# A three-batch pipeline for the integer alignment stage of a gated transformer kernel

## The chip, the cores and the metric

The kernel runs on one NeuronCore of a Trainium2 chip. The metric is the device time of one execution in microseconds (us). A core has five engines that work through instruction queues of their own and wait for each other on semaphores: TensorE (PE, matmuls and transposes into PSUM), VectorE (DVE), ScalarE (ACT), GpSimd (POOL) and SyncE (SP, which here only issues DMAs). In the rows, PEld is TensorE's weight load, and SPq and ACTq are the queues in which SP and ACT issue DMAs.

## The reference, cut to what matters

The program computes eight residual layers on x of 16 batches, 128 rows, 256 features. The change touches the stage that does the end of layer 3 (the path of a time warp is already known by then) and all of layer 4, an int8 matmul:

```python
x = x + jnp.tanh(g_xattn[1]) * _L1_xattn_ref(ctx_1024, _layernorm(x))   # expanded = scatter-add of context rows along the path
x = x + jnp.tanh(g_ffn[1]) * _L1_ffn_ref(_layernorm(x), weight_q, weight_scale, bias)

def _xla_quantized_matmul(x2d, weight_q, weight_scale):
    amax = jnp.max(jnp.abs(x2d), axis=-1, keepdims=True)
    x_scale = jnp.maximum(amax, EPS) / 127.0
    x_q = jnp.clip(jnp.round(x2d / x_scale), -128, 127).astype(jnp.int8)
    acc = x_q @ weight_q.T
    return acc * x_scale * weight_scale[None, :]      # then + bias
```

## The kernel before, in words

`build` runs the layers as stages one after another, each a block in which every engine has its own program, and all engines meet at the end of a block. The stage of the change is `stage_align_int8` (from L1129). It comes behind `stage_warp`, which ends with the write of the path to HBM (L1082), and ahead of the attention stage `L2`. It goes over the 16 batches one at a time, with all 128 rows of a batch on the partitions, so every elementwise operation is 128x256. In this document `op(b)` is the operation for batch b.

For one batch the work is, in the order of its data:

- `e(b)`, L1247: TensorE multiplies the path matrix `p` by the context `c`, in f32, into `e_ps`.
- `xa(b)`, L1206: VectorE adds the gated product to `x`. Layer 3 is done with it.
- `statistics` (L198, L201 on VectorE), `inverse_root` (L205, L207 on GpSimd) and `normalize` (`xn(b)`, L213 on VectorE) make the layer norm.
- `amax` L1224, `scale` L1227, `inv` L1229, `shifted` L1231 (times inv, plus 1.5*2^23, which rounds) and `q` L1234 (minus that constant, upper clamp, bf16) quantize on VectorE.
- `T(b)`, L1254: two transposes on TensorE of the bf16 values into `t_ps`; `qT(b)`, L1213: VectorE copies them to SBUF with the lower clamp; `a(b)`, L1260: two bf16 matmuls with the weights into `a_ps`.
- `scaled(b)` L1215, `biased(b)` L1217 and `xo(b)` L1220 on VectorE apply scale, bias, gate and residual; SP stores `xo` (L1172).

There are two buffers for x, c, p, xo and xa, and one for `e_ps`, `t_ps`, `a_ps` and the rest. `in_two_phases` writes each engine's program as steps: step b does the main part of batch b and the front part of batch b+1. The order on each engine is exactly the written one, since every queue is in order. On TensorE step b is e(b+1), T(b), a(b); on VectorE it is xa(b+1), statistics(b+1), qT(b), scaled(b), biased(b), xo(b), xn(b+1), amax(b+1) and on to q(b+1). ScalarE has no computation in this stage: it issues the 23 weight loads of three later stages (L1943 to L2127).

Of the kernel before, what the change touches and what calls it, by code (L numbers as in the profile page):

```python
# [17 lines left out]
B = 16  # L18
S = 128
# [1109 lines left out]
def stage_align_int8(k, x_in, path, x_out, later_weights):  # L1129
# [4 lines left out]
    with ExitStack() as ctx:  # L1134
# [10 lines left out]
        identb = sb("identb", [128, 128], BF16)  # L1145
        ln = LayerNorm(k, ctx, "int8_ln")
        xa = sb("xa", [128, 2, D])
        amax, scale, inv = sb("amax", [128, 1]), sb("scale", [128, 1]), sb("inv", [128, 1])
        shifted, q = sb("shifted", [128, D]), sb("q", [128, D], BF16)
        qT = sb("qT", [128, DT, S], BF16)  # L1150
        scaled, biased = sb("scaled", [128, D]), sb("biased", [128, D])
        e_ps, t_ps, a_ps = ps("e_ps", [128, 512]), ps("t_ps", [128, 1024], BF16), ps("a_ps", [128, 512])
        in_loaded = [sem(f"in_loaded{u}") for u in range(2)]
        x_stored = [sem(f"x_stored{u}") for u in range(2)]
        weights_in, weights_cast, expanded, xa_ready, step_done, qT_ps, qT_ready, acc_done, out_step, xo_ready = map(sem, (
            "weights_in", "weights_cast", "expanded", "xa_ready", "step_done", "qT_ps", "qT_ready", "acc_done", "out_step", "xo_ready"))
        with nc.Block() as block:

            @block.sync
            def _(sp):  # L1160
                def load(n, v):
                    sp.dma_start(x[v][:, :], x_in[n]).then_inc(in_loaded[v], 16)
                    sp.dma_start(c[v][:, :], k.ins["ctx_1024"][n]).then_inc(in_loaded[v], 16)
                    sp.dma_start(p[v][:, :], path[:, bass.ds(n, 1), :].rearrange("i a j -> i (a j)")).then_inc(in_loaded[v], 16)

                def step(b, u, front=True, main=True):
                    if main:
                        if not isinstance(b, int) or b + 2 < B:
                            sp.wait_ge(xa_ready, after(b + 1))
                            load(b + 2, u)  # L1170
# [8 lines left out]
                in_two_phases(sp, step)  # L1179
                for u in range(2):  # L1180
                    sp.wait_ge(x_stored[u], after(16 * B // 2))

            @block.gpsimd
            def _(pool):
                k.prime(pool)
                pool.tensor_copy(identb[:, :], k.ident[:, :]).then_inc(weights_cast, 1)
                pool.wait_ge(weights_in, after(48))
                pool.tensor_copy(w[:, :, :], w8[:, :, :].bitcast(I8)).then_inc(weights_cast, 1)
                with pool.Fori(0, B) as b:
                    ln.inverse_root(pool, b)  # L1190

            @block.scalar
            def _(act):
                for w_later in later_weights:
                    w_later.load(act)

            @block.vector
            def _(dve):
                def step(b, u, front=True, main=True):
                    nu = 1 - u  # L1200
                    n = b + 1
                    if front:
# [7 lines left out]
                    if main:  # L1210
                        dve.wait_ge(qT_ps, after(b + 1))
                        dve.wait_ge(acc_done, after(b))
                        dve.tensor_scalar(qT[:, :, :], t_ps[:, 0:D].rearrange("p (t s) -> p t s", s=S), QMIN, None, ALU.max).then_inc(qT_ready, 1)  # L1213
                        dve.wait_ge(acc_done, after(b + 1))
                        dve.scalar_tensor_tensor(scaled[:, :], a_ps[:, 0:D], scale[:, :], w_scale[:, :], ALU.mult, ALU.mult).then_inc(out_step, 1)  # L1215
                        dve.wait_ge(out_step, after(b * 2 + 1))
                        dve.tensor_tensor(biased[:, :], scaled[:, :], bias[:, :], ALU.add).then_inc(out_step, 1)  # L1217
                        dve.wait_ge(out_step, after(b * 2 + 2))
                        dve.wait_ge(x_stored[u], stores(b, u))
                        dve.scalar_tensor_tensor(xo[u][:, :], biased[:, :], k.gates[:, 5:6], xa[:, u, :], ALU.mult, ALU.add).then_inc(xo_ready, 1)  # L1220
                    if front:
                        ln.normalize(dve, n, xa[:, nu, :])
                        dve.wait_ge(ln.xn_ready, after(n + 1))
                        dve.tensor_reduce(amax[:, :], ln.xn[:, :], AX.X, ALU.max, apply_absolute_value=True).then_inc(step_done, 1)  # L1224
                        dve.wait_ge(step_done, after(n * 5 + 1))
                        dve.wait_ge(out_step, after(n * 2))
                        dve.tensor_scalar(scale[:, :], amax[:, :], QEPS, 1.0 / QMAX, ALU.max, ALU.mult).then_inc(step_done, 1)  # L1227
                        dve.wait_ge(step_done, after(n * 5 + 2))
                        dve.reciprocal(inv[:, :], scale[:, :]).then_inc(step_done, 1)  # L1229
# [4 lines left out]
                        dve.tensor_scalar(q[:, :], shifted[:, :], -ROUND, QMAX, ALU.add, ALU.min).then_inc(step_done, 1)  # L1234
                        if not main:
                            dve.wait_ge(weights_in, after(48))

                in_two_phases(dve, step)

            @block.tensor  # L1240
            def _(pe):
                def step(b, u, front=True, main=True):
                    nu = 1 - u
                    if front:
# [3 lines left out]
                        if not main:  # L1248
                            pe.wait_ge(weights_cast, after(2))
                    if main:  # L1250
                        pe.wait_ge(step_done, after(b * 5 + 5))
                        pe.wait_ge(qT_ready, after(b))
# [3 lines left out]
                    if main:  # L1256
                        pe.wait_ge(qT_ready, after(b + 1))
                        pe.wait_ge(out_step, after(b * 2))
# [4 lines left out]
                in_two_phases(pe, step)  # L1263
# [1224 lines left out]
```

## Time and profile before

| What | us |
|---|---|
| Median of 3 runs | 2017.14 (2012.15 to 2019.18) |
| The profiled execution, its own time | 2025.68 |
| Span of its trace | 2023.8 |
| int8 stage: first e(0) to last xo(15), at 1004.95 to 1102.18 | 97.2 |
| VectorE busy, 1060 to 1080 | 14.85 of 20 |
| TensorE busy, 1060 to 1080 | 7.89 of 20 |
| Granted TensorE clock in the stage | 0.50 of full |

The stage is 4.8% of the span. The trace gives for every instruction its start, its duration, and, in square brackets, how long its engine was idle before it and what released it. For an in-order engine the distance between the starts of two neighbours is the price of the first, with the handover to the second; a step's length is the sum of these distances.

### The profile page before, as it was taken

The page shows a single profiled execution, that of the slowest core. Times are in us where ns is not written, and L with a number is a line of the kernel's source. Part 1 is how long each engine was busy: PE and PEld are TensorE (multiplying, and loading weights), DVE is VectorE, ACT ScalarE, POOL GpSimd, SP SyncE. Part 2 cuts the span into 40 slices and gives each one's busy share as a digit, 9 for nine tenths or more (in the row PEclk, how much of TensorE's full clock was granted, in tenths as well). Part 3 has the DMA queues.
Part 4 walks back from the last instruction along what each step waited for, and adds up shares of the span by engine and source line. Part 5 has one row for each costly group of instructions (what it writes and reads, how often), then busy time and mean ns, then how long its engine had stood idle before and what let it go on. Part 6 is the DMA issues. An engine that isn't in the chain of part 4 may idle for free. (4 is left out here: it accounts for less than half of the span.)

```text
span 2023.8 us, 32390 instructions
## 1 busy us (share of the span) xinstructions
PE 1415.0 (70%) x9677; PEld 1190.1 (59%) x9677; DVE 1244.7 (62%) x3152; ACT 575.9 (28%) x1634; POOL 335.4 (17%) x474
## 2 busy tenths in 40 slices
PE   4659999999999660000034666666769899959998
PEld 2338888888888550000011455555658699948887
DVE  5866767676767476956676455444644366655555
ACT  2322121212121130000000344444535377723322
POOL 4740000000000010000011223222321011132221
PEclk9679999999999855555555677777879899979999
DMA  5532121212121242032342344444422111100000
GB/s 179 178 116 48 27 52 27 52 27 52 27 52 27 69 125 34 0 63 42 90 146 72 96 118 112 122 114 122 114 66 72 51 45 52 42 16 17 21 21 16
DMA packets 176316, 137.64 MB, mean 68 GB/s; under 512 B 16818, under 2 KB 170243, under 8 KB 173892
## 3 DMA queue, kind: packets, MB, share of 16 engines
q1 hardware_dynamic: 158864, 119.75, 22.7%
q10 hardware_dynamic: 17396, 17.23, 3.0%
q8 instruction: 25, 0.41, 0.1%
q14 instruction: 31, 0.25, 0.0%
HBM read 100.87 MB, written 36.06 MB: 68 GB/s over the span
## 5 line engine op out<-in xcount | busy, mean ns | idle before, releaser
L704 DVE TENSOR_TENSOR moa_oe<-moa_mask,moa_ogT 128x1024 fp32r<-128x1024 bf16 x128 | 155.4, 1224 | 36.9 <-PE moa_k_ps L93 33.8
L91 PE MATMUL moa_k_ps<-moa_w_out_hi,moa_oe 128*128 128x256 f32 x512 | 150.8, 294 | 13.5 <-DVE moa_oe L704 13.5
L1126 PE MATMUL warp_t_ps<-ident,warp_entry 128*128 128x128 f32 x1 | 0.5, 475 | 221.2 <-DVE warpb_hit L1109 221.2
L1831 PE MATMUL L_r_ps<-ident,L_prob 128*128 128x128 f32 x512 | 81.1, 295 | 101.8 <-ACT L_prob L1659 101.7
L1841 PE MATMUL L_b_ps<-L_v,L_pT 128*128 128x128 f32 x1024 | 145.8, 307 | 1.4 <-DVE L_xo L1527 0.8
L1841 PEld LDWEIGHTS L_b_ps<-L_v,L_pT 128*128 128x128 f32 x1024 | 140.6, 222 | 6.8 <-issue 6.8
L92 PE MATMUL moa_k_ps<-moa_w_out_lo,moa_oe 128*128 128x256 f32 x512 | 144.3, 282 | 0.0
L93 PE MATMUL moa_k_ps<-moa_w_out_hi,moa_oe 128*128 128x256 f32 x512 | 144.1, 281 | 0.0
L1126 PEld LDWEIGHTS warp_t_ps<-ident,warp_entry 128*128 128x128 f32 x1 | 0.2, 182 | 221.5 <-DVE warpb_hit L1109 221.5
L1831 PEld LDWEIGHTS L_r_ps<-ident,L_prob 128*128 128x128 f32 x512 | 63.6, 150 | 110.8 <-ACT L_prob L1659 105.8
L1659 ACT ACTIVATE L_prob<-L_att,L_nmax 128x128 f32<-128x128 f32 x256 | 81.4, 395 | 115.2 <-DVE L_nmax L1555 115.2
L91 PEld LDWEIGHTS moa_k_ps<-moa_w_out_hi,moa_oe 128*128 128x128 f32 x512 | 97.4, 190 | 22.3 <-issue 16.9
L1670 ACT ACTIVATE L_xnT<-L_b_ps 128x256 f32<-128x256 f32 x16 | 6.0, 377 | 351.9 <-PE L_b_ps L1763 351.9
L671 DVE COPY_PREDICATED moa_v_sel<-moa_onehot,moa_y_ps 128x512 f32<-128x512 int32 x112 | 82.2, 734 | 37.1 <-DVE moa_v_sel L671 29.8
L1468 POOL TENSOR_TENSOR L_att<-L_masked,L_mask_add 128x512 f32<-128x512 f32 x64 | 81.4, 1271 | 129.1 <-DVE L_masked L1549 129.1
L91 PE MATMUL moa_y_ps<-moa_w_value_hi,moa_xnT_hi 128*128 128x512 f32 x256 | 102.2, 399 | 0.0
L93 PE MATMUL moa_y_ps<-moa_w_value_hi,moa_xnT_lo 128*128 128x512 f32 x256 | 100.7, 393 | 0.0
L92 PE MATMUL moa_y_ps<-moa_w_value_lo,moa_xnT_hi 128*128 128x512 f32 x256 | 100.5, 393 | 0.0
L92 PEld LDWEIGHTS moa_k_ps<-moa_w_out_lo,moa_oe 128*128 128x128 f32 x512 | 97.7, 191 | 0.0
L93 PEld LDWEIGHTS moa_k_ps<-moa_w_out_hi,moa_oe 128*128 128x128 f32 x512 | 97.5, 190 | 0.0
L198 DVE BATCH_NORM_STATS2 L_ln_stats<-L_x 128x6 f32<-128x256 f32 x32 | 13.5, 422 | 128.2 <-DMA L_x<-x_after 128.2
L1659 ACT ACTIVATE L_prob<-L_s_ps,L_nmax 128x128 f32<-128x128 f32 x256 | 73.7, 385 | 13.6 <-DVE L_nmax L1604 11.3
(334 smaller groups left out, 3776.9 us busy)
## 6 DMA issues: line engine op xcount, KB each, us to landing
bounce<-L_rel SPq DMA_DIRECT2D x64, 258.0 KB, 4.5
moa_mask<-chosen SPq DMA_DIRECT2D x32, 512.0 KB, 5.8
L_shifted<-bounce SPq DMA_DIRECT2D x64, 256.0 KB, 3.7
ret_staged_values<-in_w_value_dram ACTq DMA_DIRECT2D x8, 512.0 KB, 3.8
ret_staged_outputs<-in_w_out_dram ACTq DMA_DIRECT2D x8, 512.0 KB, 3.9
ret_cT<-in_ctxT_pairs_dram SPq DMA_DIRECT2D x16, 256.0 KB, 2.8
L_x<-x_after SPq DMA_DIRECT2D x32, 128.0 KB, 2.3
L_cT<-in_ctxT_pairs_dram SPq DMA_DIRECT2D x32, 128.0 KB, 2.4
```

What stands on the lines that cost most here:

```text
L91: pe.matmul(out, x_hi, w_hi, start=first, stop=False)
L92: pe.matmul(out, x_hi, w_lo, start=False, stop=False)
L93: return pe.matmul(out, x_lo, w_hi, start=False, stop=last)
L198: dve.bn_stats(self.stats[:, :], x).then_inc(self.stats_ready, 1)
L671: dve.copy_predicated(v_sel[:, :, :], onehot[:, e, :].bitcast(I32).unsqueeze(2).to_broadcast([128, MH, MD]), y_ps[e % 2][:, :, :].rearrang ...
L704: dve.tensor_tensor(oe[e % 2][:, :, :, :].rearrange("p a m s -> p a (m s)"), mask[:, e, :, :].rearrange("p m s -> p (m s)").unsqueeze(1).t ...
L1126: pe.transpose(t_ps[:, 0:128], entry[:, :], k.ident[:, :]).then_inc(entry_T, 1)
L1468: pool.tensor_tensor(att[:, heads, :], masked[:, heads, :], mask_add[:, :].unsqueeze(1).to_broadcast([128, 4, S]), ALU.add).then_inc(added, 1)
L1659: last = act.activation(prob[:, h, :], source(h), ACT.Exp, bias=nmax[:, h:h + 1])
L1670: act.activation(xnT[:, :, :], xT_at.rearrange("p (t s) -> p t s", s=S), ACT.Copy).then_inc(xT_ready, 1)
L1831: last = pe.transpose(r_ps[g % 2][:, j, :], prob[:, 4 * g + j, :], k.ident[:, :])
L1841: last = pe.matmul(outputs[:, h // HALF, first:first + WIDE], pT[:, 4 * g + j, :], v[:, u, h // HALF, first:first + WIDE], start=True, sto ...
```

## The change

All edits are in `stage_align_int8`.

- The engines' programs are written with `in_three_phases`, a helper that is already there: step b has the part `ahead` (batch b+2: load, e, xa, statistics), `front` (batch b+1: normalize, quantize, transpose, matmul) and `middle` (batch b: output).
- The gate is multiplied into the weight scale and into the bias once, ahead of the loop (L1262, L1263 of the changed file). The output is then `scaled` with the gated weight scale, on VectorE, and `xo = scaled + xab` on GpSimd (L1200), where `xab = xa + gated_bias` was made on GpSimd too (L1204).
- VectorE's last quantizing step clamps on both sides and keeps the rounding constant, in f32 (`clipped`, L1259). The transposes (L1279) are f32. The copy `qT` out of PSUM is now an activation on ScalarE that takes the constant off (L1220), written behind the loads of the later weights in ScalarE's queue.

```diff
             @block.scalar
                 for w_later in later_weights:
                     w_later.load(act)
+                act.wait_ge(setup, after(3))
+                def step(b, u, ahead=True, front=True, middle=True, tail=True):
+                    if front:
+                        act.wait_ge(qT_ps, after(b + 2))
+                        act.wait_ge(acc_done, after(b + 1))
+                        act.activation(qT[:, :, :], t_ps[:, 0:D].rearrange("p (t s) -> p t s", s=S), ACT.Identity,
+                                       bias=minus_round[:, :]).then_inc(qT_ready, 1)
...
             @block.gpsimd
-                with pool.Fori(0, B) as b:
-                    ln.inverse_root(pool, b)
+                    if ahead:
+                        ln.inverse_root(pool, b + 2)
+                    if middle:
+                        pool.wait_ge(xab_ready, after(b + 1))
+                        pool.wait_ge(scaled_ready, after(b + 1))
+                        pool.wait_ge(x_stored[u], stores(b, u))
+                        pool.tensor_tensor(xo[u][:, :], scaled[:, u, :], xab[:, u, :], ALU.add).then_inc(xo_ready, 1)
+                    if ahead:
+                        pool.wait_ge(xa_ready, after(b + 3))
+                        pool.wait_ge(xo_ready, after(b + 1))
+                        pool.tensor_tensor(xab[:, u, :], xa[:, u, :], gated_bias[:, :], ALU.add).then_inc(xab_ready, 1)
...
             @block.tensor
-                    if front:
-                        pe.wait_ge(in_loaded[nu], loads(b + 1, nu, 3))
-                        pe.wait_ge(xa_ready, after(b + 1))
-                        pe.matmul(e_ps[:, 0:D], p[nu][:, :], c[nu][:, :], start=True, stop=True).then_inc(expanded, 1)
+                    if ahead:
+                        pe.wait_ge(in_loaded[u], loads(b + 2, u, 3))
+                        pe.wait_ge(xa_ready, after(b + 2))
+                        pe.matmul(e_ps[:, 0:D], p[u][:, :], c[u][:, :], start=True, stop=True).then_inc(expanded, 1)
-                            last = pe.transpose(t_ps[:, 128 * t:128 * t + 128], q[:, 128 * t:128 * t + 128], identb[:, :])
+                            last = pe.transpose(t_ps[:, 128 * t:128 * t + 128], clipped[:, 128 * t:128 * t + 128], k.ident[:, :])
...
             @block.vector
+                    if front:
+                        ln.normalize(dve, n, xa[:, nu, :])
+                    if ahead:
+                        dve.scalar_tensor_tensor(xa[:, u, :], e_ps[:, 0:D], k.gates[:, 1:2], x[u][:, :],
...
+                        dve.tensor_scalar(clipped[:, :], shifted[:, :], ROUND + QMIN, ROUND + QMAX, ALU.max, ALU.min).then_inc(step_done, 1)
```

The order in which the engines work is part of the change. TensorE, second step of the loop body, before. The names: `int_e_ps` is e, `int_t_ps` is T, `int_a_ps` is a; ISA and REGISTER_ALU rows are waits and their arithmetic.

```order
L1247 MATMUL int_e_ps<-int_c,int_p 128x256 [waits int8_xa_ready]
L1251 ISA
L1254 MATMUL int_t_ps<-int_identb,int_q 128x128 [waits int8_qT_ready,int8_step_done]
L1254 MATMUL int_t_ps<-int_identb,int_q 128x128
L1258 ISA [waits int8_qT_ready]
L1260 MATMUL int_a_ps<-int_w,int_qT 128x256 [waits int8_out_step]
L1260 MATMUL int_a_ps<-int_w,int_qT 128x256
```

The same place after:

```order
L1274 MATMUL int_e_ps<-int_c,int_p 128x256 [waits int8_xa_ready]
L1276 ISA
L1279 MATMUL int_t_ps<-ident,int_clipped 128x128 [waits int8_qT_ready,int8_step_done]
L1279 MATMUL int_t_ps<-ident,int_clipped 128x128
L1284 MATMUL int_a_ps<-int_w,int_qT 128x256 [waits int8_scaled_ready,int8_qT_ready]
L1284 MATMUL int_a_ps<-int_w,int_qT 128x256
```

The rows stand in the same order; the batches in them moved. Before, a step is e(b+1), T(b), a(b); after, it is e(b+2), T(b+1), a(b+1). In both the e of a batch stands directly behind the a of the batch two ahead of it.

VectorE, first step of the loop body, before, from xa(b+1) to amax(b+1):

```order
L1206 SCALAR_TENSOR_TENSOR int_xa<-int_e_ps,gates,int_x 128x256 [waits int8_xo_ready]
L198 BN_STATS int_ln_stats<-int_xa 128x6 [waits int8_xa_ready]
L200 MEMSET int_ln_pace 128x1 [waits int8_ln_stats]
L201 BN_AGGR int_ln_mv<-int_ln_stats 128x2
L1211 REGISTER_ALU
L1213 TENSOR_SCALAR int_qT<-int_t_ps 128x256 [waits int8_acc_done,int8_qT_ps]
L1215 SCALAR_TENSOR_TENSOR int_scaled<-int_a_ps,int_scale,int_w_scale 128x256 [waits int8_acc_done]
...
L1220 SCALAR_TENSOR_TENSOR int_xo<-int_biased,gates,int_xa 128x256 [waits int8_x_stored0]
L213 TENSOR_SCALAR int_ln_xn<-int_xa,int_ln_mv,int_ln_rstd 128x256 [waits int8_ln_rstd]
L1224 TENSOR_REDUCE int_amax<-int_ln_xn 128x1 [waits int8_ln_xn]
```

The whole of a VectorE step after, here step 0, which has no loop arithmetic in it:

```order
L213 TENSOR_SCALAR int_ln_xn<-int_xa,int_ln_mv,int_ln_rstd 128x256 [waits int8_ln_rstd]
L1236 SCALAR_TENSOR_TENSOR int_xa<-int_e_ps,gates,int_x 128x256 [waits int8_xab_ready,int8_expanded,int8_in_loaded0]
L1240 TENSOR_REDUCE int_amax<-int_ln_xn 128x1 [waits int8_ln_xn]
L198 BN_STATS int_ln_stats<-int_xa 128x6 [waits int8_xa_ready]
L200 MEMSET int_ln_pace 128x1 [waits int8_ln_stats]
L201 BN_AGGR int_ln_mv<-int_ln_stats 128x2
L1246 TENSOR_SCALAR int_scale<-int_amax 128x1 [waits int8_step_done]
L1250 SCALAR_TENSOR_TENSOR int_scaled<-int_a_ps,int_scale,int_scaled_weight 128x256 [waits int8_xo_ready,int8_acc_done]
L1254 RECIPROCAL int_inv<-int_scale 128x1 [waits int8_step_done]
L1256 TENSOR_SCALAR int_shifted<-int_ln_xn,int_inv 128x256 [waits int8_step_done]
L1259 TENSOR_SCALAR int_clipped<-int_shifted 128x256 [waits int8_qT_ps,int8_step_done]
```

Three of the thirteen operations left VectorE. The wait on `expanded`, which is for e(b+2), now stands behind xn(b+1), directly after clipped(b) of the step before and ahead of all quantizing work of batch b+1; before, xa(b+1) waited for e(b+1).

## Rows read from the trace of the kernel before

**Rows 1.** Windows: busy time by engine, then PEclk, DMA share, GB/s.
```profile
720.00:740.00 20.00, 13.14 (x53) 10.74 (x52) 15.71 (x58) 7.21 (x29) 3.69 (x10) 0.50 0.42 117
1060.00:1080.00 20.00, 7.89 (x22) 2.93 (x22) 14.85 (x48) 0.00 (x0) 2.95 (x8) 0.50 0.23 72
```

**Rows 2.** Timeline, one steady step: start, duration, engine, line; idle before in brackets.
```profile
1059.05 0.48 DVE L1206 SCALAR_TENSOR_TENSOR int_xa<-int_e_ps,gates,int_x 128x256 f32<-128x256 f32 x1 [0.29 <-issue]
...
1060.04 0.18 DVE L201 BATCH_NORM_AGGREGATE int_ln_mv<-int_ln_stats 128x2 f32<-128x6 f32 x1
...
1060.20 0.29 DVE L1213 TENSOR_SCALAR int_qT<-int_t_ps 128x256 bf16<-128x256 bf16 x1
...
1060.56 0.55 POOL L207 TENSOR_TENSOR int_ln_rstd<-int_ln_ve,minus_half 128x1 f32<-128x1 f32 x1
...
1060.62 0.61 PE L1260 MATMUL int_a_ps<-int_w,int_qT 128*128 128x256 bf16 x2 [1.35 <-DVE int_qT L1213]
...
1061.02 1.16 PE L1247 MATMUL int_e_ps<-int_c,int_p 128*128 128x256 f32 x2
1061.27 0.48 DVE L1215 SCALAR_TENSOR_TENSOR int_scaled<-int_a_ps,int_scale,int_w_scale 128x256 f32<-128x256 f32 x1 [0.78 <-PE int_a_ps L1260]
1061.79 0.42 DVE L1217 TENSOR_TENSOR int_biased<-int_scaled,int_bias 128x256 f32<-128x256 f32 x1
...
1062.74 0.41 DVE L213 TENSOR_SCALAR int_ln_xn<-int_xa,int_ln_mv,int_ln_rstd 128x256 f32<-128x256 f32 x1
...
1063.19 0.42 DVE L1224 TENSOR_REDUCE int_amax<-int_ln_xn 128x1 f32<-128x256 f32 x1
...
1063.74 0.15 DVE L1227 TENSOR_SCALAR int_scale<-int_amax 128x1 f32<-128x1 f32 x1
...
1064.13 0.35 DVE L1231 TENSOR_SCALAR int_shifted<-int_ln_xn,int_inv 128x256 f32<-128x256 f32 x1
1064.51 0.29 DVE L1234 TENSOR_SCALAR int_q<-int_shifted 128x256 bf16<-128x256 f32 x1
...
1064.79 0.48 DVE L1206 SCALAR_TENSOR_TENSOR int_xa<-int_e_ps,gates,int_x 128x256 f32<-128x256 f32 x1
...
1064.87 0.40 PE L1254 MATMUL int_t_ps<-int_identb,int_q 128*128 128x128 bf16 x2 [2.68 <-DVE int_q L1234]
```

**Rows 3.** Timeline: e(1), xa(1), xa(2) and ScalarE's last weight load; then xa(15), xo(15).
```profile
1009.75 1.22 PE L1247 MATMUL int_e_ps<-int_c,int_p 128*128 128x256 f32 x2 [3.58 <-DMA int_p<-path]
...
1011.09 0.48 DVE L1206 SCALAR_TENSOR_TENSOR int_xa<-int_e_ps,gates,int_x 128x256 f32<-128x256 f32 x1 [0.58 <-PE int_e_ps L1247]
...
1016.83 0.48 DVE L1206 SCALAR_TENSOR_TENSOR int_xa<-int_e_ps,gates,int_x 128x256 f32<-128x256 f32 x1
...
1017.58 1.52 ACTq L2127 DMA_DIRECT2D mix_w_down<-n_L_ffn_shared_down_dram  x1
...
1093.85 0.48 DVE L1206 SCALAR_TENSOR_TENSOR int_xa<-int_e_ps,gates,int_x 128x256 f32<-128x256 f32 x1
...
1101.70 0.48 DVE L1220 SCALAR_TENSOR_TENSOR int_xo<-int_biased,gates,int_xa 128x256 f32<-128x256 f32 x1
```

**Rows 4.** Timeline of other stages: two f32 transposes with their reader, an activation from PSUM.
```profile
1502.39 0.69 PE L2065 MATMUL lr_t_ps<-ident,lr_ln_xn 128*128 128x128 f32 x2 [0.85 <-DVE lr_ln_xn L213]
...
1503.11 0.42 DVE L2026 COPY lr_xnT<-lr_t_ps 128x256 f32<-128x256 f32 x1 [0.59 <-PE lr_t_ps L2065]
...
707.07 0.37 ACT L964 ACTIVATE dist_y2T<-dist_t_ps 128x256 f32<-128x256 f32 x1
```

**Rows 5.** Timeline of the retention stage: GpSimd and VectorE side by side.
```profile
59.81 1.27 POOL L320 TENSOR_TENSOR ret_k_parts<-ret_cT,ret_k_rot 128x512 f32<-128x512 f32 x1
59.95 1.28 DVE L213 TENSOR_SCALAR ret_ln_xn<-ret_x,ret_ln_mv,ret_ln_rstd 128x256 f32<-128x256 f32 x1 [1.00 <-POOL ret_ln_rstd L207]
...
61.15 0.40 DVE L376 TENSOR_SCALAR ret_xs<-ret_x,ret_ln_mv,ret_ln_rstd 128x256 f32<-128x256 f32 x1
61.25 0.89 POOL L324 TENSOR_TENSOR ret_kT<-ret_k_parts 128x256 f32<-128x256 f32 x1 [0.17 <-POOL ret_k_parts L320]
```

**Rows 6.** One line of the kernel, durations in ns, minimum, median, maximum: a 128x256 GpSimd addition.
```profile
L1462 POOL TENSOR_TENSOR L_res<-L_res,L_gbo x32: 724/728/781, 1148.2 to 1770.2; 128x256 f32<-128x256 f32 x32
```

More of the change, by code:

```diff
@@ L1164, in load @@
                     sp.dma_start(p[v][:, :], path[:, bass.ds(n, 1), :].rearrange("i a j -> i (a j)")).then_inc(in_loaded[v], 16)
[L1166 to L1170, printed above, removed]
+                def step(b, u, ahead=True, front=True, middle=True, tail=True):
+                    if ahead and (not isinstance(b, int) or -2 < b < B - 3):
+                        sp.wait_ge(xa_ready, after(b + 2))
+                        load(b + 3, 1 - u)
+                    if middle:
                         sp.wait_ge(xo_ready, after(b + 1))
@@ L1178, in _ @@
                 load(1, 1)
-                in_two_phases(sp, step)
+                in_three_phases(sp, step)
                 for u in range(2):
@@ L1210, in step @@
[L1210 to L1220, printed above, removed]
+                        ln.normalize(dve, n, xa[:, nu, :])
@@ L1221, in step @@
+                    if ahead:
+                        dve.wait_ge(in_loaded[u], loads(b + 2, u, 3))
+                        dve.wait_ge(expanded, after(b + 3))
+                        dve.wait_ge(xab_ready, after(b + 1))
+                        dve.scalar_tensor_tensor(xa[:, u, :], e_ps[:, 0:D], k.gates[:, 1:2], x[u][:, :],
+                                                 ALU.mult, ALU.add).then_inc(xa_ready, 1)
                     if front:
-                        ln.normalize(dve, n, xa[:, nu, :])
@@ L1227, in step @@
-                        dve.tensor_scalar(scale[:, :], amax[:, :], QEPS, 1.0 / QMAX, ALU.max, ALU.mult).then_inc(step_done, 1)
+                        dve.tensor_scalar(scale[:, nu:nu + 1], amax[:, :], QEPS, 1.0 / QMAX, ALU.max, ALU.mult).then_inc(step_done, 1)
+                    if middle:
+                        dve.wait_ge(acc_done, after(b + 1))
+                        dve.wait_ge(xo_ready, after(b - 1))
+                        dve.scalar_tensor_tensor(scaled[:, u, :], a_ps[:, 0:D], scale[:, u:u + 1], scaled_weight[:, :],
+                                                 ALU.mult, ALU.mult).then_inc(scaled_ready, 1)
@@ L1228, in step @@
+                    if front:
                         dve.wait_ge(step_done, after(n * 5 + 2))
-                        dve.reciprocal(inv[:, :], scale[:, :]).then_inc(step_done, 1)
+                        dve.reciprocal(inv[:, :], scale[:, nu:nu + 1]).then_inc(step_done, 1)
                         dve.wait_ge(step_done, after(n * 5 + 3))
@@ L1233, in step @@
                         dve.wait_ge(qT_ps, after(n))
[L1234 to L1238, printed above, removed]
+                        dve.tensor_scalar(clipped[:, :], shifted[:, :], ROUND + QMIN, ROUND + QMAX, ALU.max, ALU.min).then_inc(step_done, 1)
+                dve.wait_ge(weights_in, after(48))
@@ L1240, in _, with step @@
+                dve.tensor_scalar(scaled_weight[:, :], w_scale[:, :], k.gates[:, 5:6], None, ALU.mult).then_inc(setup, 1)
+                dve.tensor_scalar(gated_bias[:, :], bias[:, :], k.gates[:, 5:6], None, ALU.mult).then_inc(setup, 1)
+                step(-2, 0, front=False, middle=False, tail=False)
+                in_three_phases(dve, step)
             @block.tensor
             def _(pe):
-                def step(b, u, front=True, main=True):
+                def step(b, u, ahead=True, front=True, middle=True, tail=True):
@@ L1261, in step @@
                         last.then_inc(acc_done, 1)
-                in_two_phases(pe, step)
+                step(-2, 0, front=False, middle=False, tail=False)
+                pe.wait_ge(weights_cast, after(1))
+                in_three_phases(pe, step)
 def sinusoid_reversed_T():
```

50 lines of the change are left out of this document (26 added, 24 removed).

## The prediction

> **What bounds the kernel now.** The change touches one stage, so I read the windows for how full its engines are, then the timeline of one steady step, then the two ends of the stage. In the stage VectorE is busy 14.85 of 20 us and TensorE 7.89 of 20, at the lower of TensorE's two clock levels [rows 1]. The steady step shows why VectorE is not at 100%: its distances from start to start leave no idle time but 0.78 us ahead of scaled(b), where it waits for the matmuls a(b), and 0.29 us ahead of xa in every other step; the rest of the gap is handover [rows 2]. VectorE's queue is the bound. From xa(2) at 1016.83 to xa(15) at 1093.85 are 13 steps of (1093.85 - 1016.83)/13 = 5.92 us, and from xa(15) to the end of xo(15) another 8.33 [rows 3]. Loads, stores and TensorE lie beside this. The reader should see one more thing: e(b+1) starts 0.40 us behind a(b-1) [rows 2], since it stands behind it in TensorE's queue, but VectorE then still has scaled to q of that step to do, 3.5 us (1061.27 to 1064.79), so xa finds it ready.
>
> **The change part by part.** *What VectorE loses.* qT (0.29), the wait of 0.78, and biased with xo (1061.79 to 1062.74, 0.95) make 0.29 + 0.78 + 0.95 = 2.02 us a step [rows 2]. Were VectorE's queue still the bound, a step would be 5.92 - 2.02 = 3.90 us, or 3.7 by the distances alone. clipped replaces q; its output is f32 where q's was bf16. I take q's 0.29, as shifted with f32 out and a scalar pointer is 0.35 [rows 2]: at most 0.06 more.
>
> *What takes its place.* In the new order xa(b+2) stands directly behind clipped(b) and xn(b+1), and waits for e(b+2), which stands on TensorE behind a(b). a(b) needs qT(b), that needs T(b), and that needs clipped(b). So each step holds one closed loop through three engines with nothing else to hide it: clipped(b), T(b), qT(b), a(b), e(b+2), xa(b+2), and on VectorE to clipped(b+1). Nothing in the data ties e(b+2) to a(b); only the queue does. Its legs, start to start:
>
> - clipped to T: 1064.51 to 1064.87, 0.36 [rows 2].
> - T to qT: two f32 transposes take 0.69 and their reader starts 0.72 after them [rows 4], where the bf16 ones took 0.40 [rows 2].
> - qT to a: the activation of this shape takes 0.37 [rows 4], and from qT's end to a were 1060.62 - 1060.49 = 0.13 [rows 2]: 0.50.
> - a to e: 0.40 [rows 2]. The loop's arithmetic in TensorE's queue may add some tenths in one step of two; left to the range.
> - e to xa: 1009.75 to 1011.09, 1.34 [rows 3].
> - Sum: 0.36 + 0.72 + 0.50 + 0.40 + 1.34 = 3.32. Under it VectorE does only clipped and xn (0.73) and then idles about 2.6.
> - xa to clipped on VectorE, by the distances of [rows 2]: xa and bn_stats 0.99, aggregate 0.16, amax 0.55, scale with inv 0.39, scaled 0.52, shifted 0.38: 2.99.
>
> A step is 3.32 + 2.99 = 6.31 us, against 5.92: the stage's step is longer though VectorE has a third less to do.
>
> *GpSimd beside VectorE.* GpSimd gets two 128x256 additions a step, 0.73 each [rows 6], with the layer norm's two operations some 2.5 us in 6.3, so it is no bound by itself. xab and xn have slack under VectorE's 2.6 us of idling. But in the retention stage a VectorE tensor_scalar of 0.41 took 1.28 when it started 0.14 behind a GpSimd tensor_tensor, ending 0.15 behind that one's end; the other way round GpSimd's 0.73 became 0.89 behind a tensor_scalar [rows 5]. The new xo(b) meets shifted and clipped, two such tensor_scalars. rstd ends 1.07 behind the start of the aggregate (1060.04 to 1061.11 [rows 2]); in the new step that is 2.6 us after xa, and shifted starts 2.6 after xa too. So xo(b) starts just after shifted, is held to shifted's end, and then stands ahead of clipped, which waits for shifted's semaphore. I take it that clipped ends 0.14 behind the addition: about 0.40 us later. Ends: 0, if clipped gets in first, and 0.6 + 0.73 = 1.34, if xo(b) holds shifted and xab(b+2) then holds clipped. I take 0.40, as the starts lie closest to that order. Step: 6.71.
>
> The Trainium skill, SBUF — State Buffer, section "Who interferes with whom", says that GpSimd and a VectorE tensor_scalar in a two-port mode exclude each other for the whole instruction and that issue order decides who waits; the rows of the retention stage agree (1.28 for 0.41). By that rule alone every overlap costs, which gives 2034.3 or 2048.4 of the cases below and leaves 2028.3 out.
>
> *The start.* ScalarE issues 23 weight loads first, the last at 1017.58 for 1.52, to 1019.10 [rows 3]. qT(0) stands behind them, where VectorE did it early before. With 0.1 for the start, a(0) comes at 1019.7, e(2) at 1020.1 and xa(2) at 1021.44, against 1016.83: +4.6 us. clipped(0) is long ready then, since e(1) was at 1009.75. This cover also hides the two gate multiplications on VectorE, which now wait for the weights ahead of xa(0) (about 1.5 us; that would be their price without it), and the later load of batch 2. An activation needs its table loaded; I see no such instruction in the changed ACT queue, so 0.
>
> *The end.* From xa(15): 3.39 to clipped(14) (2.99 and the 0.40), 0.36 + 0.72 + 0.50 + 0.65 = 2.23 to scaled(14) (a to scaled is 1060.62 to 1061.27), then 0.52 + 0.20 + 0.38 + 0.40 = 1.50 to clipped(15), 2.23 to scaled(15), and 0.48 + 0.1 + 0.73 to the end of xo(15) on GpSimd: 10.66, against 8.33.
>
> *No cost.* Loads of batch b+3 are issued after xa(b+1) and the store of xo(b-1), more than a step ahead of e(b+3); SP's queue has no other work. The weight loads, the stage's closing and the stages around are as they were.
>
> **Sum.** xo(15) ends at 1021.44 + 13 x 6.71 + 10.66 = 1119.33, against 1102.18: +17.2 us. The profiled execution (2025.68, of which 2023.8 is span) would be 2042.8. It lies 8.5 us above the median of the three runs, and I put the difference on the median: 2017.14 + 17.2 = 2034.3.
>
> **The rivals.**
>
> - *No hold between GpSimd and VectorE.* Step 6.31, end 9.86: 1021.44 + 82.03 + 9.86 = 1113.3, +11.1 us: 2028.3. For it: starts within 0.1 us of each other can fall either way. Against: [rows 5].
> - *A double hold*, shifted and clipped each behind an addition: 0.94 more a step, over 15 steps 14.1: +31.3, 2048.4. For it: GpSimd's two additions follow each other closely. It needs xo(b) to start ahead of shifted.
> - *The loop does not close* (the faster side): TensorE's e(b+2) is done before VectorE asks. The place is the wait on `expanded`. The step pays off only if clipped to xa is under 5.92 - 2.99 = 2.93 us, and the whole stage only if it also wins back 4.6 at the start and 1.5 at the end, 0.47 a step: under 2.46. If it vanished, VectorE's own 2.99 + 0.73 = 3.72 would be the step: 1021.44 + 48.4 + 9.86 = 1079.7, -22.5 us: 1994.7. Against: the order of TensorE's queue has e behind a in every step, and the legs sum to 3.32.
> - *TensorE at its upper clock level in this stage.* Halving its parts of the loop (0.69, 0.40, 1.22) saves at most 1.15 us a step, 5.16 (5.56 with the hold). With the hold, 1021.44 + 72.3 + 9.3 = 1103.0, +0.9: 2018.0. Against: TensorE would be busy about 0.69 + 0.61 + 1.22 = 2.5 of 6.7 us, no more than now (7.89 of 20), and a stage with 13.14 of 20 stood at the lower level too [rows 1].
> - *The change does not do what it says.* The overlap of three batches exists only in the code: that is my forecast, not a rival.
>
> **How the numbers follow.** About 0.3%, 6 us, is what a measurement of this kernel can tell from no change. Single hold 45%, no hold 25%, double hold 12%: all slower by over 6 us, 82%. Upper clock or legs that are shorter than their nearest rows, within 6 us: 12%. No closed loop, or much shorter legs: faster, 6%. The range goes from 2024 (no hold, with the start 1 us and the legs 0.25 a step cheaper) to 2049 (double hold).
>
> **What would show it.** In the new profile xa should be idle for some 2.5 us before each start, released by TensorE's e; steps should be 6.3 to 6.8 us; xa(2) should start near 1021.4 with qT(0) directly behind the last ACT DMA; VectorE's busy share should fall from 0.74 to about 0.5; clipped should show 0.7 instead of 0.29 (or shifted about 1.0). The prediction is wrong if xa starts with no idle before it, if steps are under 5.9, or if qT(0) runs before 1019.

## The result and the profile after

The changed kernel takes 2028.87 us (median of 7 runs, 2021.08 to 2033.59), the kernel before 2016.24 (7 runs, 2010.28 to 2023.59): a ratio of 1.0056 on record, 95% interval 1.0037 to 1.0075, so 11.3 us slower (7.5 to 15.1). The two medians alone are 12.6 apart, inside that interval. On another chip, with 5 runs beside 19 of before, it was 1.0058 (1.0045 to 1.0071).

The profiled execution of the changed kernel took 2026.02 us, 0.34 us more than that of before; two single executions scatter by more than the change is worth. Inside the trace the stage can be measured by itself. From the first e(0) to the end of xo(15) it was 97.2 us; now it is 1111.08 - 1001.94 = 109.1, so +11.9, which fits the measured 11.3. The next stage's first matmul starts 111.8 us after e(0), against 99.9, so nothing is given back in the handover. What stands behind it can't be compared from single traces: it took 910.6 us in this execution of the changed kernel and 920.8 in another, with 919.0 in that of before.

The timeline of one steady step of the changed kernel, from xa(b+2) to the next (start, duration, engine, line; idle before in brackets), which answers to [rows 2]:

```profile
1057.66 0.48 DVE L1236 SCALAR_TENSOR_TENSOR int_xa<-int_e_ps,gates,int_x 128x256 f32<-128x256 f32 x1 [2.09 <-PE int_e_ps L1274]
1058.06 0.41 DVE L1240 TENSOR_REDUCE int_amax<-int_ln_xn 128x1 f32<-128x256 f32 x1
1058.39 0.42 DVE L198 BATCH_NORM_STATS2 int_ln_stats<-int_xa 128x6 f32<-128x256 f32 x1
1058.85 0.18 DVE L201 BATCH_NORM_AGGREGATE int_ln_mv<-int_ln_stats 128x2 f32<-128x6 f32 x1
...
1058.96 0.15 DVE L1246 TENSOR_SCALAR int_scale<-int_amax 128x1 f32<-128x1 f32 x1
1059.08 0.48 DVE L1250 SCALAR_TENSOR_TENSOR int_scaled<-int_a_ps,int_scale,int_scaled_weight 128x256 f32<-128x256 f32 x1
...
1059.38 0.69 POOL L207 TENSOR_TENSOR int_ln_rstd<-int_ln_ve,minus_half 128x1 f32<-128x1 f32 x1
1059.48 0.15 DVE L1254 RECIPROCAL int_inv<-int_scale 128x1 f32<-128x1 f32 x1
1059.67 0.35 DVE L1256 TENSOR_SCALAR int_shifted<-int_ln_xn,int_inv 128x256 f32<-128x256 f32 x1
1059.89 0.72 POOL L1200 TENSOR_TENSOR int_xo<-int_scaled,int_xab 128x256 f32<-128x256 f32 x1
1060.06 0.70 DVE L1259 TENSOR_SCALAR int_clipped<-int_shifted 128x256 f32<-128x256 f32 x1
1060.68 0.94 DVE L213 TENSOR_SCALAR int_ln_xn<-int_xa,int_ln_mv,int_ln_rstd 128x256 f32<-128x256 f32 x1
1060.76 0.72 POOL L1204 TENSOR_TENSOR int_xab<-int_xa,int_gated_bias 128x256 f32<-128x256 f32 x1
...
1060.82 0.69 PE L1279 MATMUL int_t_ps<-ident,int_clipped 128*128 128x128 f32 x2 [3.19 <-DVE int_clipped L1259]
1061.54 0.47 ACT L1220 ACTIVATE int_qT<-int_t_ps,int_minus_round 128x256 bf16<-128x256 f32 x1 [5.43 <-PE int_t_ps L1279]
...
1062.07 0.61 PE L1284 MATMUL int_a_ps<-int_w,int_qT 128*128 128x256 bf16 x2 [0.57 <-ACT int_qT L1220]
...
1062.65 1.22 PE L1274 MATMUL int_e_ps<-int_c,int_p 128*128 128x256 f32 x2
...
1063.99 0.48 DVE L1236 SCALAR_TENSOR_TENSOR int_xa<-int_e_ps,gates,int_x 128x256 f32<-128x256 f32 x1 [2.36 <-PE int_e_ps L1274]
```

One follows the other from engine to engine: clipped, T, qT, a, e, xa, with 2.09 and 2.36 us of VectorE idling for e. This step is 1063.99 - 1057.66 = 6.33 us; the other of the loop body's two is 6.06. The window of the stage, then the grouped waits (who waited for whom: us in total, times, longest) show the same in sum; the window answers to [rows 1]:

```profile
1060.00:1080.00 20.00, 7.50 (x20) 3.10 (x20) 12.77 (x36) 1.42 (x3) 7.55 (x15) 0.50 0.23 69
```

```profile
PE int_t_ps L1279 <- DVE int_clipped L1259: 50.4, 16, 3.4
...
DVE int_xa L1236 <- PE int_e_ps L1274: 35.5, 13, 8.9
```

VectorE's busy time fell only from 14.85 to 12.77 of 20 us, though it has three operations fewer, since clipped and xn now last longer (0.70 and 0.94, where q and xn took 0.29 and 0.41). TensorE's did not rise, and its clock stayed at 0.50.

The start, which answers to [rows 3] (the timeline again):

```profile
1001.94 1.22 PE L1274 MATMUL int_e_ps<-int_c,int_p 128*128 128x256 f32 x2 [17.71 <-DMA int_p<-path]
...
1010.98 0.69 PE L1279 MATMUL int_t_ps<-ident,int_clipped 128*128 128x128 f32 x2 [2.70 <-DVE int_clipped L1259]
...
1016.94 1.60 ACTq L2153 DMA_DIRECT2D mix_w_down<-n_L_ffn_shared_down_dram  x1
1018.67 0.47 ACT L1220 ACTIVATE int_qT<-int_t_ps,int_minus_round 128x256 bf16<-128x256 f32 x1 [253.07 <-issue]
1019.20 0.13 PEld L1284 LDWEIGHTS int_a_ps<-int_w,int_qT 128*128 128x128 bf16 x2 [7.94 <-ACT int_qT L1220]
...
1020.76 0.48 DVE L1236 SCALAR_TENSOR_TENSOR int_xa<-int_e_ps,gates,int_x 128x256 f32<-128x256 f32 x1 [8.92 <-PE int_e_ps L1274]
```

T(0) is done at 1011.67 and waits 7 us for ScalarE to issue the last of its weight loads. The stage's three parts then are:

| us | Before | After | Difference | Forecast |
|---|---|---|---|---|
| e(0) to xa(2) | 11.9 | 18.8 | +6.9 | +4.6 |
| 13 steps, xa(2) to xa(15) | 77.0 (5.92 each) | 80.2 (6.17) | +3.1 | +10.3 |
| xa(15) to the end of xo(15) | 8.3 | 10.2 | +1.8 | +2.3 |
| Sum | 97.2 | 109.1 | +11.9 | +17.2 |

### The profile page after: what moved, and what is told of

Its sections match the earlier page's. It is cut to its first block and busy times, and to the rows that moved or that the text cites. A ratio compares the mean times of both kernels' runs of the same rounds, so it can differ in the third digit from the quotient of the medians.

```text
span 2024.3 us, 32375 instructions
## 1 busy us (share of the span) xinstructions
PE 1419.2 (70%) x9677; PEld 1193.5 (59%) x9677; DVE 1236.6 (61%) x3106; ACT 583.8 (29%) x1650; POOL 358.0 (18%) x506
## 5 line engine op out<-in xcount | busy, mean ns | idle before, releaser
L1220 ACT ACTIVATE int_qT<-int_t_ps,int_minus_round 128x256 bf16<-128x256 f32 x16 | 7.6, 473 | 335.9 <-issue 253.1
```

## The experiments

All ratios are to the kernel before, from executions on the same chip. The steps and parts of a stage are read from each run's timeline as above, one execution each. The last two variants ran on another chip than the rest.

**The changed kernel once more**, as the reference of what follows.

> The changed kernel itself once more, beside the others on this chip. Both theories: 1.0056 times the kernel before (1.0037 to 1.0075), and the stage's 13 steps from xa(2) to xa(15) in 80.2 us (6.17 each) against 77.0.

Measured: 1.0058 (1.0045 to 1.0071); steps 6.17, e(0) to xa(2) 17.4, stage 107.7. The mean step repeats to 0.01 us, the start varies by 1.4.

**The order of TensorE's queue.**

```diff
-                    if ahead:
-                        pe.wait_ge(in_loaded[u], loads(b + 2, u, 3))
-                        pe.wait_ge(xa_ready, after(b + 2))
-                        pe.matmul(e_ps[:, 0:D], p[u][:, :], c[u][:, :], start=True, stop=True).then_inc(expanded, 1)
+                    if ahead and (not isinstance(b, int) or b + 3 < B):
+                        expand(b + 3, nu)      # the same three lines for batch b + 3
...
-                step(-2, 0, front=False, middle=False, tail=False)
+                expand(0, 0)
+                expand(1, 1)
```

> The changed kernel with one thing moved: TensorE does e(b+3) ahead of T(b+1) and a(b+1), so e of a batch no longer stands behind the matmuls of the batch two ahead of it. Theory (the loop clipped, T, qT, a, e, xa closes only through TensorE's queue): xa starts without idle time, a step falls from 6.17 to 3.9 to 4.3 us, and since the start stays late the stage loses 12 to 14 steps of 2 us, 24 to 29 us: ratio to before 0.990 to 0.994. Rival (ScalarE's copy and GpSimd's additions hold the step, not the queue): a step stays over 5.5 us and the ratio over 1.001.

Measured: 0.9940 (0.9927 to 0.9953), the stage 82.1 us, 25.6 less than the changed kernel's on this chip, and faster than the kernel before too. Two rows of its grouped waits:

```profile
PE int_e_ps L1272 <- DMA int_p<-path: 41.9, 15, 17.7
...
DVE int_xa L1236 <- PE int_e_ps L1272: 5.6, 7, 2.4
```

VectorE's idling for e fell from 35.5 to 5.6 us. The rival, that ScalarE and GpSimd hold the step, falls: both do what they did. The start is not repaired, it only shows one step later: xa(2) comes 11.7 us after e(0), but xa(3) another 7.5. From xa(4) on the steps are 4.2 to 4.6 us; my 3.9 to 4.3 was a little low, and xa is not free of idle time, because e now often waits for the load of its path matrix. The loads of a batch are issued behind the store of the batch before, and that had been covered by the longer step.

**ScalarE's queue.**

```diff
-                for w_later in later_weights:
-                    w_later.load(act)
...
-                in_three_phases(act, step)
+                for b in range(-1, B - 1):
+                    step(b, b % 2)
+                    for out, in_, s, n in issues[2 * b + 2:2 * b + 4]:      # the 23 loads, collected in their order
+                        act.dma_start(out, in_).then_inc(s, n)
```

> The changed kernel with ScalarE's 23 loads of later weights issued two at a time behind qT(0), qT(1) and so on, instead of all ahead of qT(0). Theory (qT(0) waits for those issues, and all else for qT(0)): xa(2) comes 11 to 13 us after e(0) instead of 18.8, the steps stay at 6.17, so 6 to 8 us less than the changed kernel: ratio to before 1.001 to 1.003. Rival (the start is held by the loads of x, context and path, which queue behind the weights' bytes): xa(2) stays over 17 us after e(0), ratio as the changed kernel.

Measured: 1.0016 (1.0008 to 1.0025); e(0) to xa(2) 11.8 us, steps 6.21 with one of 7.41, stage 102.7. The first activation now runs 9.7 us after e(0), and the weight loads stand behind it:

```profile
1012.33 0.47 ACT L1230 ACTIVATE int_qT<-int_t_ps,int_minus_round 128x256 bf16<-128x256 f32 x1 [243.02 <-PE int_t_ps L1293]
1012.35 0.91 ACTq L1237 DMA_DIRECT2D lr_u<-in_L_ffn_U_dram  x2
```

xa(2) comes as early as in the kernel before (11.9): the whole loss at the start goes with the queue of issues. It is over half of the change's cost: 6.9 of 11.9 us in the first pair of traces, 5.6 of 10.5 in the second. In the one long step e waits 1.05 us for the load of its path matrix. The rival, the loads of x, context and path, would give an early xa(2) in this run as well, since the weights' bytes move away from the start with their issues. What excludes it is the changed kernel's trace above: T(0) is done, the activation starts 0.13 us behind the last issue (1018.54), and a(0), e(2) and xa(2) follow it without a wait for a load.

**GpSimd beside VectorE.**

```diff
                     if middle:
+                        if front:
+                            pool.wait_ge(step_done, after(b * 5 + 10))
                         pool.wait_ge(xab_ready, after(b + 1))
```

> The changed kernel with one wait added on GpSimd: xo(b) starts only when clipped(b+1) is done, so that no GpSimd addition runs beside shifted and clipped. Theory (the addition holds clipped for some 0.4 us, and clipped is on the loop): clipped falls from 0.66 to 0.29 us, a step from 6.17 to 5.75 to 5.85, 4 to 6 us in all: ratio to before 1.002 to 1.004. Rival (clipped's longer duration is only a longer record, and T started no later for it): clipped may read 0.29, but the step stays within 0.1 of 6.17 and the ratio at that of the changed kernel.

Measured: 1.0030 (1.0019 to 1.0041); steps 5.76 instead of 6.17, the end 9.1 instead of 10.2. The timeline of this kernel, the same place:

```profile
1063.68 0.35 DVE L1258 TENSOR_SCALAR int_shifted<-int_ln_xn,int_inv 128x256 f32<-128x256 f32 x1
1064.07 0.29 DVE L1261 TENSOR_SCALAR int_clipped<-int_shifted 128x256 f32<-128x256 f32 x1
1064.28 0.41 DVE L213 TENSOR_SCALAR int_ln_xn<-int_xa,int_ln_mv,int_ln_rstd 128x256 f32<-128x256 f32 x1
...
1064.66 0.72 POOL L1202 TENSOR_TENSOR int_xo<-int_scaled,int_xab 128x256 f32<-128x256 f32 x1 [0.59 <-DVE int_clipped L1261]
```

clipped falls from 0.70 to 0.29 and the mean step by 0.41: the longer duration is real time on the loop. xn, which an addition held too, falls from 0.95 to 0.41, but that was hidden under the wait for e.

**The f32 transposes.**

```diff
-        shifted, clipped = sb("shifted", [128, D]), sb("clipped", [128, D])
+        shifted, clipped = sb("shifted", [128, D]), sb("clipped", [128, D], BF16)
...
-                        act.activation(qT[:, :, :], ..., ACT.Identity, bias=minus_round[:, :]).then_inc(qT_ready, 1)
+                        act.activation(qT[:, :, :], ..., ACT.Copy).then_inc(qT_ready, 1)
...
-                        dve.tensor_scalar(clipped[:, :], shifted[:, :], ROUND + QMIN, ROUND + QMAX, ALU.max, ALU.min)
+                        dve.tensor_scalar(clipped[:, :], shifted[:, :], -ROUND, QMAX, ALU.add, ALU.min)
...
-                            last = pe.transpose(t_ps[:, 128 * t:128 * t + 128], clipped[:, 128 * t:128 * t + 128], k.ident[:, :])
+                            last = pe.transpose(t_ps[:, 128 * t:128 * t + 128], clipped[:, 128 * t:128 * t + 128], identb[:, :])
```

`t_ps` and the identity are bf16 too.

> The changed kernel with the quantized values in bf16 again: clipped takes the rounding constant off and clamps above, the transposes are bf16, ScalarE only copies (the lower clamp is left out; no value lies below it). Theory (the transposes are a leg of the loop, 0.69 in f32 and 0.40 in bf16): a step falls by 0.25 to 0.35 us, 3.5 to 5 us in all: ratio to before 1.003 to 1.005. Rival (the f32 transposes hide somewhere): step within 0.1 of 6.17, ratio 1.005 to 1.007.

Measured: 1.0033 (1.0020 to 1.0045); steps 5.79, 0.38 less. Its timeline:

```profile
1059.61 0.40 PE L1278 MATMUL int_t_ps<-int_identb,int_clipped 128*128 128x128 bf16 x2 [3.20 <-DVE int_clipped L1258]
1060.04 0.38 ACT L1220 ACTIVATE int_qT<-int_t_ps 128x256 bf16<-128x256 bf16 x1 [5.14 <-PE int_t_ps L1278]
...
1060.48 0.61 PE L1283 MATMUL int_a_ps<-int_w,int_qT 128*128 128x256 bf16 x2 [0.48 <-ACT int_qT L1220]
```

T to qT is 0.43 instead of 0.72 to 0.80, and qT to a is 0.44 instead of 0.53. The second part I had not expected: the activation without the bias operand is shorter, 0.38 against 0.47. The type of its input changed with it, but the activation of [rows 4], f32 and without a bias operand, took 0.37 too. The Trainium skill, ScalarE: Activation LUTs, section "What ACT_TABLE_LOAD costs", puts 93 ns on each per-partition operand; these rows agree (0.47 less 0.38).

**The order on VectorE.**

```diff
+                    if ahead:
+                        dve.wait_ge(xa_ready, after(b + 3))
+                        ln.statistics(dve, b + 2, xa[:, u, :])
                     if front:
                         dve.wait_ge(ln.xn_ready, after(n + 1))
                         dve.tensor_reduce(amax[:, :], ln.xn[:, :], AX.X, ALU.max, apply_absolute_value=True)
-                    if ahead:
-                        dve.wait_ge(xa_ready, after(b + 3))
-                        ln.statistics(dve, b + 2, xa[:, u, :])
```

> The changed kernel with VectorE's statistics(b+2) ahead of amax(b+1), so that each operation again stands next to the one that needs its result, as in the kernel before. Theory (the prediction's 2.99 us from xa to clipped was too long because it took handovers between dependent neighbours, and the new order puts independent ones side by side): xa to clipped grows from 2.40 to 2.6 to 2.9, a step from 6.17 to 6.35 to 6.65, ratio to before 1.007 to 1.009. Rival (the 2.40 comes from fewer waits and registers, not from the order): 2.40 stays within 0.1, ratio as the changed kernel.

Measured: 1.0074 (1.0060 to 1.0088), an interval that overlaps that of the changed kernel; the steps, which repeat better, carry the reading: 6.39, 0.22 more. The end takes 11.0 instead of 10.2.

```profile
1060.65 0.48 DVE L1236 SCALAR_TENSOR_TENSOR int_xa<-int_e_ps,gates,int_x 128x256 f32<-128x256 f32 x1 [2.09 <-PE int_e_ps L1274]
1061.17 0.43 DVE L198 BATCH_NORM_STATS2 int_ln_stats<-int_xa 128x6 f32<-128x256 f32 x1
...
1061.73 0.39 DVE L1243 TENSOR_REDUCE int_amax<-int_ln_xn 128x1 f32<-128x256 f32 x1
...
1062.15 0.15 DVE L1246 TENSOR_SCALAR int_scale<-int_amax 128x1 f32<-128x1 f32 x1
```

The statistics start 0.52 behind xa, whose result they need; amax, which does not need it, started 0.40 behind it (1057.66 to 1058.06 above), though xa lasts 0.48 in both. amax to scale is 0.42 here, and 0.33 from amax to the independent bn_stats above. xa to clipped grew from 2.40 to 2.58 (1063.23 - 1060.65), just under the 2.6 to 2.9 that I expected: the order explains 0.2 of the 0.6 us by which the prediction's 2.99 was too long. Of the 0.41 that is left, 0.22 stands between scale and shifted. The other 0.20 stands ahead of scale: amax to scale is 0.42 here and was 0.55 before, aggregate to the next 0.09 and was 0.16. Neither is a matter of what the neighbours need of each other: scale needs amax in both kernels, and what follows aggregate doesn't need it in either. The kernel before has one wait more between amax and scale, for its output steps (`out_step`), and the 0.55 stands only inside its loop; in its first and last batch, outside the loop, it is 0.45. The 0.16 is that of one of its loop body's two steps; in the other it is 0.09 (1054.07 to 1054.16). So the rival of this run, fewer waits and registers, is right in part, with some 0.1 us at amax and some at aggregate.

**Repairs together.** First the queue's order, ScalarE's spread loads and the late xo:

> The three edits together: e(b+3) ahead of T(b+1) on TensorE, ScalarE's loads two at a time behind the qT, xo(b) on GpSimd only after clipped(b+1). Theory (with the queue's loop, the late start and the hold gone, the loads are next: they are issued behind the store of the batch before, and xo now comes later): steps 4.4 to 4.9 us, xa(2) 11 to 13 us after e(0), stage 75 to 82 us against 97.2 before: ratio 0.989 to 0.992. Rival (VectorE alone sets the step): 3.4 to 3.8 us, ratio under 0.986.

Measured: 0.9925 (0.9911 to 0.9938), stage 83.7 us, steps 4.99 on the mean, all three a little above what I gave; xa(2) comes 9.3 us after e(0), earlier than I gave. They alternate between 3.4, which is VectorE alone, and 6.2 to 8.1. Its timeline shows one of the long ones, from the store to the e that waits for the loads behind it:

```profile
1030.86 0.29 DVE L1275 TENSOR_SCALAR int_clipped<-int_shifted 128x256 f32<-128x256 f32 x1
...
1031.45 0.80 POOL L1202 TENSOR_TENSOR int_xo<-int_scaled,int_xab 128x256 f32<-128x256 f32 x1 [0.99 <-DVE int_clipped L1275]
...
1032.42 0.35 SPq L1175 DMA_DIRECT2D x_after<-int_xo  x1
...
1033.32 0.33 SPq L1165 DMA_DIRECT2D int_x<-x_after  x1
...
1034.32 0.33 SPq L1167 DMA_DIRECT2D int_p<-path  x1
...
1036.58 1.22 PE L1288 MATMUL int_e_ps<-int_c,int_p 128*128 128x256 f32 x2 [3.51 <-DMA int_p<-path]
...
1037.83 0.48 DVE L1252 SCALAR_TENSOR_TENSOR int_xa<-int_e_ps,gates,int_x 128x256 f32<-128x256 f32 x1 [3.05 <-PE int_e_ps L1288]
```

Steps are longer than with the queue's order alone (4.64). The late xo pushes the store, and the loads stand behind the store in SP's queue. That it is the late xo which costs here is argued and not shown, since the spread weight loads are the other difference: the loads of x and p also took 2.5 and 2.1 us to land, against 2.1 and 1.9. No run has one without the other. Then the same with SP's loads a step earlier:

```diff
-                    if ahead and (not isinstance(b, int) or -2 < b < B - 3):
-                        sp.wait_ge(xa_ready, after(b + 2))
-                        load(b + 3, 1 - u)
+                    if b + 4 < B:
+                        sp.wait_ge(xa_ready, after(b + 3))
+                        load(b + 4, u)
...
```

> The same with each batch's loads issued one step earlier on SP, ahead of the store of xo instead of behind it. Theory (the loads were next): TensorE's e no longer waits for a load, VectorE has no idle time to speak of, steps 3.3 to 3.9 us, stage 65 to 72 us: ratio 0.983 to 0.987. Rival (the loop through T, ScalarE and a to scaled, or GpSimd's additions, hold the step): steps over 4.2 us and scaled or xn waits; ratio as without this edit.

Measured: 0.9844 (0.9831 to 0.9858), stage 67.7 us, steps 3.74. This kernel beats both: 1.6% under the kernel before and 2.1% under the changed one on the same scale. Its window, with the columns of [rows 1]:

```profile
1020.00:1040.00 20.00, 12.86 (x34) 5.83 (x35) 16.88 (x64) 2.37 (x5) 12.71 (x24) 0.50 0.79 232
```

VectorE is busy 16.9 of 20 us, and the DMA share, 0.23 before in this stage's middle, is 0.79. Over the whole stage it is 0.67 (195 GB/s) against 0.43 (127 GB/s), so nearly the same bytes move in 0.70 of the time. In this kernel the late xo stands beside xa and amax, and holds neither of them:

```profile
1015.57 0.48 DVE L1256 SCALAR_TENSOR_TENSOR int_xa<-int_e_ps,gates,int_x 128x256 f32<-128x256 f32 x1
1015.64 0.72 POOL L1206 TENSOR_TENSOR int_xo<-int_scaled,int_xab 128x256 f32<-128x256 f32 x1 [1.08 <-DVE int_clipped L1279]
1015.97 0.41 DVE L1260 TENSOR_REDUCE int_amax<-int_ln_xn 128x1 f32<-128x256 f32 x1
```

Two variants of it. Without the late xo:

> TensorE's e first, ScalarE's loads spread, SP's loads a step earlier, but GpSimd's xo(b) free to start as soon as scaled(b) is there. Theory (a GpSimd addition holds clipped and xn, 0.4 and 0.5 us, and with VectorE's queue the bound again both lie in the step): steps grow from 3.74 to 4.3 to 4.7 us, 7 to 12 us in all: ratio to before 0.988 to 0.990, against 0.984 with the wait. Rival (VectorE idles for e and for a by about as much, so that the hold hides): steps within 0.25 of 3.74, ratio 0.983 to 0.986.

Measured: 0.9868 (0.9844 to 0.9892); steps 3.87 to 3.89 from xa(3) to xa(10), 4.06 on the mean of 13, stage 72.6. Both theories missed: the additions hold clipped (0.70) and xn (0.95), together 0.95 us more than alone, but the step grew by 0.32 only. Of the other 0.63, 0.46 had been VectorE's idling for e and a: 8.0 us in the 13 steps with the wait on GpSimd, 2.0 without it. The rest was not followed. The two ratios' intervals overlap; the stage's 4.9 us are read from one execution each.

With bf16 transposes:

> The four edits and the bf16 transposes together. Theory (VectorE still idles some 0.2 to 0.5 us a step for TensorE, behind the transposes' and the copy's legs, which the bf16 form shortens by 0.38): steps 3.4 to 3.7 us, ratio to before 0.981 to 0.984. Rival (what is left is the loads' landing, with the later weights on the same DMA engines): steps within 0.1 of 3.74, ratio 0.984 to 0.986.

Measured: 0.9840 (0.9817 to 0.9862); steps 3.67, stage 65.5. By the numbers alone this decides nothing, as 3.67 lies in both ranges. The waits speak for the rival: VectorE no longer idles for a (2.5 us in the 13 steps before this edit), but it idles for e 7.9 us instead of 5.5, and e waits 12.9 us for loads instead of 9.8. The shorter legs are given back there, and the steps fell by 0.07 only. Early in the stage they are 2.8 to 3.7, later 4.2 to 5.5, each of these behind a load. The DMA page of this kernel for 1000 to 1070 (issue, count, size, us to landing):

```profile
int_x<-x_after SPq DMA_DIRECT2D x15, 128.0 KB, 3.6
int_c<-in_ctx_dram SPq DMA_DIRECT2D x15, 128.0 KB, 3.3
```

Both took 2.1 in the changed kernel's steady part, and 2.1 as well in the kernel with the queue's order alone, which has steps of 4.2 to 4.6 us and no weights beside them. That speaks for the later weights' traffic as the reason; no run separates it from the step of 3.7.

## Why the prediction was right, and where it was off

The direction and the mechanism were right. 2034.3 was forecast for 2028.87, within the range (2024 to 2049). The measured time lies on the rival without a hold (2028.3), and yet the hold is there. The 0.40 that this rival leaves out, the 0.59 too much for VectorE's part of the step and a start that was put 2.3 us too short happen to cancel in it. Judged by the time alone, the wrong case would have been picked. Point by point:

- *VectorE sheds work and is no longer the bound.* Right. Three operations left it, it idles 2.1 to 2.4 us a step, and the stage is longer.
- *The closed loop through TensorE's queue.* Right, and shown by moving the one matmul: 25.6 us of stage.
- *Its legs.* The forecast had 0.36 and a hold of 0.40 for clipped to T, 0.72, 0.50, 0.40 and 1.34. Measured in the step above: 0.76, 0.72, 0.53, 0.58 and 1.34; in the other step of the pair 0.83, 0.80, 0.53, 0.40 and 1.10. The sums are 3.93 and 3.66, against 3.72.
- *xa to clipped on VectorE.* This term was wrong: 2.40 and not 2.99, 0.59 a step or 7.7 us in 13, more than the whole miss of 5.9. I summed start-to-start distances of the old order, and these hold waits between an operation and the next one that needs its result, and the arithmetic of the old loop's extra wait. From the two timelines: amax's share fell from 0.55 to 0.33, xa with bn_stats from 0.99 to 0.86 (0.40 and 0.46), aggregate from 0.16 to 0.11, scale, inv and scaled from 0.91 to 0.71; shifted stayed (0.38 and 0.39). Moving the statistics back returned 0.18 of it. The 0.20 around scaled comes from scaled standing between scale and inv: scale to scaled is 0.12 where scale to inv was 0.19, and scaled to inv is 0.40 where scaled to biased was 0.52, each time an independent neighbour for a dependent one. This reading rests on rows; no run moved scaled.
- *GpSimd's hold.* Right in place and size: clipped 0.70 for 0.29, and 0.41 less a step without it. That the hold would be neither 0 nor 1.34 was read from two starts 0.1 us apart; the measured distance is 0.22 (1059.67 to 1059.89), with shifted first. At the end of the stage, where no rstd of that step stands ahead of xo(14), the starts are 0.03 apart and shifted is the one that is held, 0.90 for 0.35. So the double hold was near, and my choice had some luck in it:

```profile
1106.56 0.90 DVE L1256 TENSOR_SCALAR int_shifted<-int_ln_xn,int_inv 128x256 f32<-128x256 f32 x1
1106.59 0.72 POOL L1200 TENSOR_TENSOR int_xo<-int_scaled,int_xab 128x256 f32<-128x256 f32 x1 [1.85 <-DVE int_scaled L1250]
```

- *The start.* The cause was right, the size was 4.6 for 6.9 (5.5 in the second profile). I took the end of ScalarE's issues from the trace of before, as an absolute time, and ignored that it and e(0) both move with the DMA traffic: counted from the first ACT issue the 23 loads took 20.7 us before (998.36 to 1019.10) and 22.5 after (996.00 to 1018.54), and e(0) came 6.6 us behind it before and 5.9 after. Together that is 2.5 us, the whole miss of this term.
- *The end.* +1.8 for +2.3, for the same reason as the steps.
- *The signs.* Idle xa (2.1 to 2.4 us) and clipped (0.70) came as said. The steps (6.17) lie below the 6.3 to 6.8 given, through the term above. VectorE's busy share fell to 0.64 and not to 0.5: the holds count as busy time, and xn's I had left out since it hides in the idle time. xa(2) at 1020.76 is near the 1021.4 only because e(0) came 3 us earlier. qT(0) ran at 1018.67, which is by the letter one of the signs of being wrong ("before 1019"); it stood 0.13 us behind the last issue all the same, so the wait was as described, and an absolute time was the wrong sign to give.
- *The upper clock, the vanished loop.* Neither occurred; the clock stood at 0.50 even with the loads a step earlier, with TensorE busy 12.86 of 20 us.
- *Loads cost nothing.* Right for this kernel only. As soon as the loop was opened e waited for them, and I had not priced them.

## What to carry to other kernels

When a pipeline is made deeper, write down each engine's queue with batch numbers and look for a cycle within one step: here work for the batch ahead stood on TensorE behind work for the batch at hand, and that made a loop that the removed work, which lay outside it, did not shorten. Start-to-start distances are prices of pairs and not of instructions; after a reordering, take a duration less the overlap for neighbours that are independent and the full distance for those that are not, and read both outside the loop's arithmetic. And an engine that was free for DMA issues is not free for work on the critical path until those issues are gone.

## What the runs showed of the hardware

- A VectorE instruction that needs the one ahead of it starts about 0.1 us later than one that does not: 0.52 (xa to bn_stats, scaled to biased) against 0.40 (xa to amax, scaled to inv), each behind an operation of 0.48 us. The Trainium skill, VectorE: DVE Perf Modes, section "The DRAIN you can't avoid", says of a chain of eight copies that a semaphore after each costs nothing extra; in these rows a wait for the neighbour's result does cost.
- A 128x256 VectorE tensor_scalar was held by a GpSimd instruction in each of three places: 0.70 for 0.29, 0.95 for 0.41, 0.90 for 0.35. xa (0.48), amax (0.41) and bn_stats (0.42) were not, in the kernel with the loads a step earlier, nor was scaled (0.48) in that with bf16 transposes besides.
- ScalarE's DMA issue has no fixed length. The same 512 KB load took 2.85 us to issue behind 16 others (1006.18) and 0.37 with two loads a step (1061.44 in the kernel with ScalarE's loads spread). All 23 in a row took 22.5 us.
